# The residual of a three-block feed-forward network held in PSUM, and a new order of its second use

### What does this kernel compute?

```python
def layernorm(x): return (x - mean(x)) / sqrt(var(x) + 1e-5)

def rglru_branch(x, Wp1, bp1, Wp2, bp2, conv_w, conv_b, Wa, ba, Wx, bx, Lam, Wp3, bp3):
    x1 = gelu(x @ Wp1.T + bp1)
    x2 = relu((x @ Wp2.T + bp2) @ conv_w.T + conv_b)
    r, i = sigmoid(x2 @ Wa.T + ba), sigmoid(x2 @ Wx.T + bx)
    a = exp(-8 * softplus(-Lam) * r)
    g = sqrt(1 - a * a) * (i * x2)
    h_t = a_t * h_(t-1) + g_t                 # scan over the 512 tokens
    return (x1 * h) @ Wp3.T + bp3

def lru(u, x_re, x_im, nu_log, theta_log, gamma_log, B_re, B_im, C_re, C_im, D):
    lam = exp(-exp(nu_log)) * exp(1j * exp(theta_log))
    xn = lam * (x_re + 1j * x_im) + exp(gamma_log) * (u @ (B_re + 1j * B_im).T)
    return 2 * real(xn @ (C_re + 1j * C_im).T) + u @ D.T

def ffn(x, q, scales, biases, lora_a, lora_b, gamma, beta):
    h = x
    for blk in range(3):
        y = qlora(h, 2 * blk)                 # w = (q / 7.5 - 1) * scale per group of 16
        y = gelu(layernorm(y) * gamma[blk] + beta[blk])
        h = qlora(y, 2 * blk + 1) + h         # y @ w.T + bias + (y @ la.T) @ lb.T
    return h

def reference(x, ...):                        # x: (8, 512, 256)
    x = x + rglru_branch(layernorm(x), ...)
    x = x + ffn(layernorm(x), ...)
    x = x + lru(layernorm(x), ...)
    return x + ffn(layernorm(x), ...)         # the same weights again
```

### What does the change do?

The residual h no longer lies in SBUF. The transposes of LN2 and LN4 write into one PSUM tensor `BB`, with both pairs of a channel in one bank; the second layers of blocks 0 and 1 accumulate onto it (`start=False`), and the biases, which are not added to the bank, come in when the parts are made. `H` is no longer used in the network. The high part of channel 0 is made by ScalarE in the first use and by VectorE in the second; all low parts are made by VectorE, from PSUM; the copies of h (`norm_whole`) and the updates (`h_update`) go. At the start of a use the parts are made by channel instead of by tile. In the second use the pairs have their own banks for the first layer, and the transposes of the other pair stand between the two halves (channel 0 high, then the rest) of the first layer.

```diff
@@ -187,7 +188,8 @@
         A = [ctx.enter_context(nc.psum_tensor(f"A{i}", [P, S], F32)) for i in range(2)]
         T = ctx.enter_context(nc.psum_tensor("T", [P, KC, S], F32))
-        B = [ctx.enter_context(nc.psum_tensor(f"B{i}", [P, S], F32)) for i in range(2)]
+        BB = ctx.enter_context(nc.psum_tensor("BB", [P, KC, S], F32))
+        B = [BB[:, c] for c in range(KC)]
         XA = ctx.enter_context(nc.psum_tensor("XA", [P, KC, PT], F32))
         XB = ctx.enter_context(nc.psum_tensor("XB", [P, KC, D], F32))
...
@@ -250,10 +252,11 @@
         def norm_bank(r, t):
+            if r in (LN2, LN4):
+
+                return BB[:, :, t * P:(t + 1) * P]
             if r == LN1 and t >= TPP:
                 bank = (flat(XA[:]), flat(XB[:]))[t % TPP]
-            elif r == LN4 or (r == LN2 and t >= TPP):
-                bank = B[t % TPP]
             else:
                 bank = T[:, t % TPP]
             return bank[:, 0:D].rearrange("p (c t) -> p c t", c=KC)
@@ -261,18 +264,30 @@
         def lru_bank(t):
             return (A[t] if t < TPP else (flat(XA[:]), flat(XB[:]))[t % TPP])[:, 0:D]
-        def ffb_bank(t):
-
-            return B[t][:, 0:D] if t < TPP else lru_bank(t)
+        def ffa_bank(use, j, i):
+
+            return lru_bank(TPP * j + i) if use else A[i][:, 0:D]
+
+        def ffb_bank(use, t):
+
+            return B[t][:, 0:D] if t < TPP else lru_bank((t, t - TPP)[use])
         def lora_bank(i):
-            return flat3(B[i - 1]) if i in (1, 2) else XB[:]
+            return flat3(T[:, i - 1]) if i in (1, 2) else XB[:]
+
+        def h_bank(j, c):
+
+            return BB[:, c, j * PT:(j + 1) * PT]
         def ffn(use, b):
             return NBLK * use + b
+
+        def h_bias(b, c):
+
+            return col(V_B1, c) if b == 0 else b13[:, c:c + 1]
         def nh(use, b, j):
...
@@ -365,23 +379,25 @@
             def turn_norm(r, j):
+                into_h = r in (LN2, LN4)
                 for t in tiles(j):
                     pe.wait_ge(ln_norm, NT * r + t + 1)
-                    if r == LN2 and t >= TPP:
-                        pe.wait_ge(wf_done, 3)
-                    elif r != LN1 and t >= TPP:
+                    if into_h and t >= TPP:
+                        pe.wait_ge(n_lo, NT * r + TPP)
+                    elif r == LN3 and t >= TPP:
                         pe.wait_ge(n_lo, NT * r + t - TPP + 1)
-                        if r == LN4:
-                            pe.wait_ge(h_copy[1], t - TPP + 1)
                     elif r == LN2:
-                        pe.wait_ge(ti_done, KC * NPAIR)
+                        for c in range(KC):
+                            pe.wait_ge(x2_done[c], 1)
                     elif r == LN3:
                         pe.wait_ge(g_done, KC * NPAIR * NBLK)
                     elif r == LN4:
                         pe.wait_ge(x_done, NT * 2)
                         pe.wait_ge(lrow_ready, 1)
                     for c in range(KC):
-                        ins = pe.transpose(norm_bank(r, t)[:, c], NRM[:, t, c * P:(c + 1) * P], ident[:])
+
+                        ins = pe.matmul(norm_bank(r, t)[:, c], NRM[:, t, c * P:(c + 1) * P], ident[:], is_transpose=True,
+                                        start=(t == 0 or not into_h), stop=True, skip_group_check=into_h)
                     ins.then_inc(ln_turn, 1)
...
@@ -458,26 +474,26 @@
                     linear_tokens_low(A[i][:, 0:D], W_P3, HL[j], i, 1).then_inc(p3_mm, 1)
-            ff_banks = [bank[:, 0:D] for bank in A]
-
             def ffa_row(use, b, j, i):
-                if b == 0 and j == 0:
-                    pe.wait_ge(x_done, (TPP, NT * 2)[use] + i + 1)
+                if b == 0 and (use or j == 0):
+                    pe.wait_ge(x_done, (TPP, NT * 2)[use] + TPP * j + i + 1)
+                elif use:
+                    pe.wait_ge(ff_norm, NT * ffn(use, b - 1) + TPP * j + i + 1)
                 else:
                     pe.wait_ge(ff_norm, NT * ffn(use, b) + TPP * (j - 1) + i + 1)
-                add_row(ff_banks[i], (R_B0, R_B2, R_B4)[b])
-
-            def ffa(use, b, j):
+                add_row(ffa_bank(use, j, i), (R_B0, R_B2, R_B4)[b])
+
+            def ffa(use, b, j, between=None):
                 slot = W_FF0 + 2 * b
-                out = ff_banks
+                out = [ffa_bank(use, j, i) for i in range(TPP)]
                 ln = NT * (LN2, LN4)[use]
                 if use == 0 and j == 0:
                     pe.wait_ge(wf_hi, 2 * b + 1)
                     pe.wait_ge(wf_lo, 2 * b + 1)
                 for i in range(TPP):
-                    if i or b == j == 0:
+                    if i or b == j == 0 or use:
                         ffa_row(use, b, j, i)
                 def high_share(i, k):
@@ -485,9 +501,9 @@
                         pe.wait_ge((h_hi0, h_hi1)[k], nh(use, b - 1, j) + 1)
                     else:
                         if (use, j) == (1, 1):
-                            pe.wait_ge(n_hi_last, i + 1)
+                            pe.wait_ge(n_hi_last, k + 1)
                         else:
-                            pe.wait_ge(n_hi, ln + TPP * j + i + 1)
+                            pe.wait_ge(n_hi, ln + KC * j + k + 1)
                     linear_tokens_high(out[i], slot, HH[j], i, k)
                 def low_share(i):
@@ -495,12 +511,14 @@
                         if b:
                             pe.wait_ge((h_lo0, h_lo1)[k], nh(use, b - 1, j) + 1)
                         else:
-                            pe.wait_ge(n_lo, ln + TPP * j + i + 1)
+                            pe.wait_ge(n_lo, ln + KC * j + k + 1)
                         ins = linear_tokens_low(out[i], slot, HL[j], i, k)
                     ins.then_inc(a_mm, 1)
                 for i in range(TPP):
                     high_share(i, 0)
+                if between:
+                    between()
                 for i in range(TPP):
                     high_share(i, 1)
                     low_share(i)
@@ -514,7 +532,7 @@
                         if t == TPP * j:
                             if f % NBLK == 0 and j == 0:
                                 if use == 0:
-                                    pe.wait_ge(h_copy[use], TPP)
+                                    pe.wait_ge(wf_done, 3)
                                 else:
                                     pe.wait_ge(n_lo, NT * (LN3 + 1))
                             else:
...
@@ -532,33 +550,28 @@
                     pe.wait_ge(wf_hi, 2 * b + 2)
                     pe.wait_ge(wf_lo, 2 * b + 2)
                 slot = W_FF0 + 2 * b + 1
-                n = nh(use, b, j)
-                if b == 0 and j == 0:
-                    pe.wait_ge(h_copy[use], NT)
-                else:
-                    pe.wait_ge(h_done, KC * n)
                 for m in range(KC):
                     for k in range(KC):
                         pe.wait_ge(g_hi, KC * (NPAIR * f + j) + k + 1)
                         for wp in range(2):
-                            pe.matmul(B[m][:, 0:PT], W[:, slot, wp, k, m * P:(m + 1) * P], GH[j][:, k, :],
-                                      start=(k == 0 and wp == 0), stop=False)
+                            pe.matmul(h_bank(j, m), W[:, slot, wp, k, m * P:(m + 1) * P], GH[j][:, k, :],
+                                      start=False, stop=False, skip_group_check=True)
                     for k in range(KC):
                         pe.wait_ge((g_lo0, g_lo1)[k], NPAIR * f + j + 1)
-                        ins = pe.matmul(B[m][:, 0:PT], W[:, slot, 0, k, m * P:(m + 1) * P], GL[j][:, k, :],
-                                        start=False, stop=(k == KC - 1))
+                        ins = pe.matmul(h_bank(j, m), W[:, slot, 0, k, m * P:(m + 1) * P], GL[j][:, k, :],
+                                        start=False, stop=(k == KC - 1), skip_group_check=True)
                     ins.then_inc(b_mm, 1)
             def ffb_tokens_begin(use, j, i):
                 if j == 0:
-                    pe.wait_ge(h_done, KC * NPAIR * (NBLK - 1) * (use + 1))
+                    pe.wait_ge((h_lo0, h_lo1)[i], NPAIR * (NBLK - 1) * (use + 1))
                 elif use == 0:
                     pe.wait_ge(lru_done, 1)
                     pe.wait_ge(wf_done, NLIN)
                 else:
-                    pe.wait_ge(x_done, NT * 2 + TPP + i + 1)
-                out = ffb_bank(TPP * j + i)
+                    pe.wait_ge(ff_norm, NT * ffn(use, NBLK - 1) + i + 1)
+                out = ffb_bank(use, TPP * j + i)
                 add_row(out, R_B5)
                 for part in (HH, HL):
                     for c in range(KC):
@@ -658,37 +671,49 @@
             turn_norm(LN2, 0)
             lora(3)
-            def ffn_layers(use, beside):
-                for b in range(NBLK):
-                    ffa(use, b, 0)
-                    if b:
-                        ffb(use, b - 1, 1)
-                    else:
-                        turn_norm((LN2, LN4)[use], 1)
```

(172 more changed lines are left out.)

11 lines of the change are left out of this document (5 added, 6 removed).

### Where does the old version spend its time?

How to read it: one execution, slowest core, us unless ns; L and a number is a source line. 1 busy time by engine, 2 the same in 40 slices (tenths; PEclk the granted TensorE clock), 3 DMA queues, 4 the chain that set the end, 5 groups by cost and what they waited for, 6 DMA issues and landing times.

```text
span 122.9 us, 2227 instructions; the slowest of 8 cores (121.6 to 122.9 us)
## 1 busy us (share of the span) xinstructions
PE 110.1 (90%) x720; PEld 96.1 (78%) x720; DVE 101.5 (83%) x343; ACT 73.2 (60%) x190; POOL 57.7 (47%) x93
## 2 busy tenths in 40 slices
PE   6999962999996799498999999989998999999991
PEld 6999842999875688397778798866785989998890
DVE  1998999657999999999998869985979887788352
ACT  5002860459990149887678969344459878787720
POOL 6324395000213698787497868621336144434300
PEclk9999997569999999999999999999999999999998
DMA  2799999996000000000000000000000000000023
GB/s 48 170 295 311 273 180 404 385 295 243 19 3 0 5 0 3 0 3 0 0 5 0 0 0 0 5 0 0 0 3 0 0 5 0 3 0 0 0 72 103
DMA packets 3824, 8.70 MB, mean 71 GB/s; under 512 B 570, under 2 KB 1092, under 8 KB 3524
## 3 DMA queue, kind: packets, MB, share of 16 engines
q1 hardware_dynamic: 3812, 8.56, 22.8%
HBM read 8.03 MB, written 0.52 MB: 70 GB/s over the span
## 4 chain that ended last, share of the span: by engine, by line
PE 38%; DVE 37%; POOL 8%; issue 7%; ACT 6%; DMA 2%; POOLq 0%; DVEq 0%
PE A L345 6%; PE B L544 5%; PE A L348 4%; POOL rstd L933 4%; PE T L522 4%; DVE GH L1050 3%; DVE HL L1053 3%; DVE GL L1053 3%; PE B L548 3%; PE T L329 2%; PE B L608 2%; DVE NRM L1081 2%; POOL rstd L939 2%; DMA vec<-vectors 2%; PE A L340 2%
## 5 line engine op out<-in xcount | busy, mean ns | idle before, releaser
L345 PE MATMUL A<-W,HH 128*128 128x256 f32 x120 | 19.8, 285 | 1.1 <-DVE HH L1050 1.1
L939 POOL TENSOR_TENSOR rstd<-ss,mhalf 128x1 f32<-128x1 f32 x24 | 13.8, 591 | 11.0 <-ACT SQ L800 10.9
L345 PEld LDWEIGHTS A<-W,HH 128*128 128x128 f32 x120 | 16.4, 189 | 2.0 <-DVE HH L1050 1.4
L933 POOL TENSOR_TENSOR rstd<-ve,mhalf 128x1 f32<-128x1 f32 x16 | 8.8, 575 | 16.9 <-ACT NRM L720 11.2
L348 PE MATMUL A<-W,HL 128*128 128x256 f32 x60 | 14.3, 308 | 0.3 <-POOL HL L928 0.2
L808 ACT ACTIVATE NRM<-A,rstd 128x256 f32<-128x256 f32 x24 | 11.4, 475 | 3.5 <-POOL rstd L939 3.0
L800 ACT ACTIVATE SQ<-A,root_eps 128x256 f32<-128x256 f32 x24 | 11.3, 474 | 3.6 <-PE A L348 3.4
L819 ACT ACTIVATE G<-T,vec,gam 128x256 f32<-128x256 f32 x24 | 12.2, 559 | 2.1 <-PE T L522 1.4
L928 POOL TENSOR_TENSOR HL<-H,HH 128x256 fp32r<-128x256 f32 x10 | 7.8, 778 | 8.6 <-ACT HH L813 5.4
L1400 DVE SCALAR_TENSOR_TENSOR H<-B,vec,H 128x256 f32<-128x256 f32 x16 | 7.5, 481 | 5.1 <-PE B L548 4.9
L720 ACT ACTIVATE NRM<-X,sbias 128x256 f32<-128x256 f32 x12 | 6.0, 504 | 9.1 <-DVE sbias L1063 9.1
(11 more groups left out here) (240 smaller groups left out, 284.9 us busy)
## 6 DMA issues: line engine op xcount, KB each, us to landing
QI<-q SPq DMA_DIRECT2D x6, 256.0 KB, 15.4
WF<-scales SPq DMA_DIRECT2D x6, 256.0 KB, 15.6
BN<-lru_b SPq DMA_DIRECT2D x1, 1024.0 KB, 13.6
CT<-lru_c SPq DMA_DIRECT2D x1, 1024.0 KB, 15.2
X<-x SPq DMA_DIRECT2D x2, 256.0 KB, 5.7
WFOLD<-w_fold SPq DMA_DIRECT2D x1, 512.0 KB, 6.4
WGATE<-w_gates SPq DMA_DIRECT2D x1, 512.0 KB, 8.0
WP<-w_p SPq DMA_DIRECT2D x2, 256.0 KB, 8.4
```

The costliest lines, as they stand in the source:

```text
L345: pe.matmul(out, hi[:, k, i * P:(i + 1) * P], W[:, slot, wp, k, :], start=(first and wp == 0), stop=False)
L933: pool.tensor_tensor(rstd[:, t:t + 1], ve[:, t:t + 1], mhalf[:], ALU.pow).then_inc(ln_rstd, 1)
L939: pool.tensor_tensor(rstd[:, t:t + 1], ss[:, t:t + 1], mhalf[:], ALU.pow).then_inc(ff_rstd, 1)
```

### What were the times without the change?

| | us |
|---|---|
| time, median of 3 runs | 124.92 (124.84 to 125.02) |
| profiled execution, its own time | 124.69 |
| its span, slowest core | 122.9 (cores 121.6 to 122.9) |
| TensorE busy / weight loads | 110.1 (90%) / 96.1 (78%) |
| VectorE busy | 101.5 (83%) |
| ScalarE busy | 73.2 (60%) |
| GpSimd busy | 57.7 (47%) |
| 60 to 75 us (first use): TensorE, VectorE, ScalarE, GpSimd busy | 14.79, 12.82, 12.03, 11.14 |
| 100 to 115 us (second use): TensorE, VectorE busy | 15.00, 11.63 |

### What was expected?

The prediction took VectorE as nearly always busy in the first use, handing the chain to GpSimd and TensorE, and TensorE as the second use's bound. Terms: -2.0 + 0.8 + 0.7 = -0.5 us, giving 124.4 us, range 122.9 to 126.0.

### Faster or slower?

The edit hardly moved the run time (+0.27%).

| | before | after |
|---|---|---|
| time, us, median (20 runs each) | 124.84 (124.45 to 125.02) | 125.20 (124.42 to 125.38) |
| ratio, 95% interval | | 1.0027 (1.0015 to 1.0039) |
| span of the profiled execution, slowest core | 122.9 | 123.5 |
| spans of its eight cores | 121.6 to 122.9 | 120.8 to 123.5 |
| VectorE busy | 101.5 | 94.7 |

The change made the kernel 0.27% slower. In the profiled executions the cores now differ by 2.7 us where they differed by 1.3 us, so one core's trace is not enough.

What follows compares the result with a forecast made beforehand.

Steps and rivals of the forecast that it cites:

- First use, said to give 2.0 us: Four residual updates of the first use: VectorE saves 1.0 us a step, half counted as time, -2.0 us in all.
- Second use, steps, said to cost 0.2 us in each of four: Steps of the second use: wait for h's low part vanishes, a GELU wait appears; net +0.8 us over four.
- The new wait for the GELU's parts: Second layer in the second use: GELU's low part comes after the layer wants it, a wait of about 0.5 us.
- the 0.28 us that the prediction read off one wait: Each step of the second use before the change: 0.28 us waiting for the low part of h, which should vanish.
- Second use, entry, said to cost 0.7 us: Entry of the second use: second pair's squares start about 0.5 us later, first layer's high half precedes transposes; +0.7 us.
- The rival that the prediction named: First use, bound by VectorE's other chains, gives only 0.6 us; second loses 1.5 us: 125.8 us; chance of slower 0.34.

### Why was the prediction wrong?

The prediction said 124.4 us, faster by 0.4%; measured were 125.2 us against 124.84, slower by 0.27%. "First use" and "second use" are the two passes through the feed-forward network; times by stage are of the profiled execution's cores.

- **The main cause.** The second use lost 1.0 us in every core, and the gain of the first use, 1.15 us where the clock stayed up, turned into a loss of 0.4 us in six of eight cores, in which TensorE was granted half its clock for some 3.4 us. With either of the two undone alone the kernel is no longer slower: with only the order of the second use put back it took 123.86 us, and with only TensorE's idle time in the first use filled with matmuls it took 124.63 us, against 124.82 us before. TensorE's new order in the second use is the larger: it costs 1.4 us in every core (30.25 against 28.85 us), and 1.3 us of the median, against 0.55 us for the idle time.
- **First use, said to give 2.0 us: the step that failed.** The prediction took VectorE's saving as 1.0 us in each of four updates of h, and half of it as time. In the first use VectorE's operations on h took 2.2 us an update before (core 3: two additions of 0.48, a high part of 0.51, a low part of 0.74) and take 1.4 us after (two low parts of 0.48, a high part of 0.47), so the saving is 0.8 us: the second low part costs 0.48 us, not the 0.37 us that was assumed. With the copies of h gone as well VectorE had 4.7 us less to do over the first use, but that gave 1.15 us in cores at full clock, not 2.0: 0.3 us up to the end of the first second layer (`ffb`), then 0.4 us in the first of three steps and nothing in the two others, and 0.5 us in the rest. One reason is shown. VectorE makes the low part of channel 0 ahead of the high part of channel 1, and the first of these waits for ScalarE, which stands in its own norms; TensorE then waits for a part that could have been ready (two matmuls in 0.51 instead of 0.24 us, at 75.15 us). In the groups from 55 us on VectorE is idle for 6.6 us behind ScalarE there. With those two operations exchanged the changed kernel took 123.98 us instead of 125.20, and one of the two steps that had gained nothing fell from 4.71 to 4.27 us. The other stayed at 5.11 us, as in the kernel before, and its limit stays open.
- **The clock, which had no term.** ScalarE waits for both tiles of the first pair of LN2, so the squares of the second pair begin 0.2 us later and TensorE idles 1.92 instead of 1.68 us ahead of their transposes. The prediction had priced this same wait at the entry of the second use, and not at that of the first. After 1.68 us of idle time no core of eight lost its clock; after 1.9 us six of eight did, and eight matmuls took 3.29 instead of 1.89 us. The kernel before with nothing but this wait added idles 1.9 us as well, and four of eight cores drop; the changed kernel with this idle time filled by fourteen matmuls has the drop in none. The Trainium skill, "TensorE: Matmul & The Clock Gate", Part 1, lists two states of the clock, 1.2 GHz after idle time and 2.4 GHz under sustained work, and says that the chip's watch on activity runs by itself and is not started by the kernel. The trace agrees on the levels (0.50 and 1.00), and cores that run the same program with the same idle time come out on either side (1.92 us in core 4 with the drop and in core 5 without it).
- **Why six slow cores cost so little.** The loss of such a core against before is 0.4 + 1.0 = 1.4 us, but the time rose by 0.36. Four of the six had kept their clock at 20 to 26 us, where all eight cores of before lost it, and came to the first addition of the RG-LRU output to x at 38.0 to 38.8 us instead of 40.2 to 41.7; their last matmul ends at 118.0 to 118.9 us. The other two had lost it there as well and end at 120.5 and 120.9 us, against 120.3 us for the slowest of before. The time is that of the slowest of eight, and it rises less than most of the cores. The spans of the other executions fit this, where no core went beyond 125 us: of the kernel before 36 of 168 cores had a span of 120.4 us or less, of the changed kernel with the idle time filled 19 of 88, and of the changed kernel none of 160. In the median the slowest core took 123.0 us before, 122.8 us with the idle time filled and 123.4 us in the changed kernel.
- **Second use, steps, said to cost 0.2 us in each of four: right in size for a step, by two errors that offset each other.** Measured 0.16 us in each of the three steps that can be told apart (4.25 against 4.09); the first lies in the entry. The new wait for the GELU's parts is 0.68 us, not 0.5, and the old step held more waiting than the 0.28 us that the prediction read off one wait: its transposes, in two pairs, took 0.73 us, and four in a row take 0.44 us. With the order put back a step takes 3.93 us, so the new order costs 0.32 us, and the rest of the change (h in PSUM, its parts by VectorE, banks for each pair) gives 0.16 us.
- **Second use, entry, said to cost 0.7 us: about right, in part by offsetting errors.** The stretch from LN4's first transpose to the end of the first second layer lost 0.76 us (8.97 against 8.21), and it holds the first of the four steps too, for which the prediction had 0.9 us together. Of this 0.52 us is the order, as putting it back brings 8.45 us; the other 0.24 us is in what stays. The likely source is that the high parts wait for both transposes: ScalarE starts the second pair's squares 1.51 us after LN4's first transpose instead of 1.26 us, so 0.25 us later and not 0.5 us. That was not undone by itself.
- **The end** gave 0.26 us that the prediction didn't name (8.53 against 8.79 us). Its cause stays open.

In sum, the prediction had -2.0 + 0.8 + 0.7 = -0.5 us; in a core at full clock it was -1.15 + 0.76 + 0.48 - 0.26 = -0.17 us, and with the drop of 1.55 us, which the filled idle time removes, +1.4 us. So the first use fell 0.85 us short, the second use lost 1.0 us where 1.5 had been forecast, and the clock added 0.55 us: together 0.9 us, where the forecast missed the time by 0.86 us. The rival that the prediction named, a first use that gives only 0.6 us and a second that loses 1.5 us, had the right side but neither of these sizes and no word of the clock.

### What carries over to other kernels?

Before VectorE work is counted as saved time, ask what its queue will then wait for: an operation that depends on another engine should not stand ahead of one that TensorE needs and that depends on nothing else; exchanging two such operations was worth 1.2 us here. Read the longest idle stretch of TensorE ahead of each stage, treat 0.2 us more of it as a risk to the clock of what follows (here 1.9 us had the drop and 1.7 us had not), and compare the granted clock of all cores by stage, not the mean of the slowest. When transposes are moved nearer to the layer that uses their result, count the latency of the engines between them (2.0 us from GELU to low parts) against the matmuls that are left in between (1.0 us here).

### What did the runs show of the hardware?

- An idle stretch of 1.68 us ahead of the transposes left the granted clock at 1.00 in eight of eight cores. With 1.86 to 1.93 us it was granted at 0.50 right after in six of eight (the changed kernel), four of eight (the kernel before with one more wait), and five of eight in each of the two other kernels that kept the idle stretch. With 0.19 to 0.25 us of it left, the rest filled, it was in none.
- Half clock for some 3.4 us cost 1.55 us of the first use in the changed kernel and 0.5 us in the kernel before with one more wait and the same idle stretch. There 0.8 us was lost at first, and the next two steps took 0.26 and 0.10 us less than in cores without the drop.
- In the profiled execution of the changed kernel eight cores with one program ended their last matmul between 118.0 and 120.9 us; they differ in when and how often the clock was lowered.
